# A decoder layer on 8 cores: three float32r products or one float32 product, carried scans, joint weight steps and new engine orders

## Chip, cores and metric

The kernel runs on all 8 cores of one Trainium2 chip. No core talks to another. The metric is the device time in microseconds (us) of the slowest core.

## What is computed

A batch of 4 rows of 1024 tokens with 256 features passes through a mixing layer with cumulative sums over the tokens, an attention over the tokens so far and a context of 77, and a feed-forward layer whose inputs and weights are rounded to a 4-bit grid in blocks of 16. Cut to what matters:

```python
Q = x @ WQ.T; K = x @ WK.T; invQ = Q @ Winv.T; invK = K @ Winv.T
z = jnp.cumsum(x, axis=1) / counts
fwd_r = Q @ V_b * jnp.cumsum(K @ W_b, axis=1)
inv_r = jnp.cumsum(invK @ V_b, axis=1) * (invQ @ W_b)
tri_r = Q @ V_t * jnp.cumsum(K @ W_t, axis=1) * (z @ X_t)
out = (sum_fwd + alpha_bi * sum_inv + alpha_tri * sum_tri) / counts   # x U.T, + counts * bias
...
normed = rmsnorm(hidden); v_pool = concat([normed, context])
attn = softmax(mask(normed @ q_w.T @ (v_pool @ k_w.T).T * scale))
alpha = sigmoid(hidden @ gate_w.T + gate_b)
h = (1 - alpha) * hidden + alpha * (attn @ v_pool)
...
scale = max(abs(block of 16)) / 6; q = nearest grid value of x / scale, times scale
y = q(silu(q(x) @ q(w_gate).T) * (q(x) @ q(w_up).T)) @ q(w_down).T
```

Each layer is applied to a layer norm of x and added to x.

## The kernel before

Two cores share a batch row. Both compute the mixing layer for all 8 tiles of 128 tokens (h is a half of four tiles, p a pair of two), and each then takes one tile of every pair: four slots s = 0 to 3. Each engine runs its own list of calls, written out by hand at the end of its block; semaphores order them. A wait holds everything behind it in its engine's list.

Products whose operands don't come as they are from memory go through `mm_parts` (lines 931 to 936): both operands are split into a high part, rounded to float32r by ScalarE (`copy`, line 609), and a low part, the rest, made by VectorE (`low`, line 1272). Three products, high by high, high by low and low by high, are summed in PSUM. This is done in `project` (line 974), `queries`, `gate`, `logits` and `gate_up` (line 1148). Other products are plain float32: the mixing product `make_y` (ranks by `out_w` at line 1031, and a one-row product of counts and bias at line 1033), attention values (line 1124), `down` (line 1174), and the transposes (line 959 and others).

Mixing: `project` makes eight banks of PSUM, `scan` (line 1354) sums over the tokens of a half, with `pair_sums_of`, `carry_on` and `offsets_of` (lines 1380, 1381) carrying the sums from pair to pair; `products` (line 1388) multiplies by the other factor; `trilinear` (line 1403, VectorE) and `add_ranks` (line 414, GpSimd) make the ranks for `make_y`. `x1_tile` (line 1410) adds the result to X.

Attention, per slot: `logits`, `maximum`, `exp_slot`, `turn_prob`, `turned_copy`, `values`, `mix_slot` (VectorE), then on GpSimd `gate_mixed`, `add_hid` and `x2_slot`. A power of minus one half for each norm is made on GpSimd (lines 391, 420, 465).

Weights of the feed-forward layer come in 12 pieces q (8 for gate and up, 4 for down) of 352 or 384 columns per partition. Each piece passes `w_maxima` (VectorE, line 1519), `w_scales_of` (lines 1523, 1524), `w_inverses` (line 1528), `w_scale` (GpSimd, line 445), `w_square` and `w_floor` (ScalarE), `w_add` and `w_subtract` (GpSimd, lines 450, 455), `w_rescaled` (GpSimd for five pieces, line 461; VectorE for seven, line 1534), `w_turned_of` (VectorE, line 1547), and for gate and up `weights_high` and `w_low_of`. x and h pass the same steps per slot. `gate_up` of slot 0 waits for the low parts of all eight pieces. `last_sum` (line 1590) adds the down projection to X, and SyncE stores it.

## Time and profile before

| | |
|---|---|
| Time, median of 3 runs | 144.41 us (144.31 to 145.12) |
| Profiled execution: span of its slowest core | 143.0 us (cores 137.7 to 143.0) |
| TensorE busy | 119.2 us, 514 matmul records |
| VectorE busy | 115.5 us, 326 instructions |
| GpSimd busy | 92.8 us, 125 instructions |
| ScalarE busy | 67.7 us, 159 instructions |

The span runs from the first to the last instruction of a core; the time of a run holds what lies around it too. A float32 product leaves two records in the trace, a float32r product or a float32 transpose one. Records of TensorE overlap, since products are pipelined, so the cost of one in a row of many is the distance between starts. The line of granted clock gives tenths of full speed. DVE is VectorE, ACT ScalarE, POOL GpSimd, PEld the weight load of TensorE.

### The profile page before, as it was taken

How to read it: one execution, taken by the hardware profiler on the slowest of the kernel's cores; microseconds unless marked ns; L12 is line 12 of the kernel's file. 1: busy time of each engine (PE TensorE's matmuls, PEld its weight loads, DVE VectorE, ACT ScalarE, POOL GpSimd, SP SyncE). 2: the span in 40 equal slices, each digit the busy share in tenths (PEclk: the TensorE clock that was granted, in tenths of full speed). 3: DMA queues.
4: the chain of work that ended last, by engine and by line, in shares of the span. 5: the costliest groups of instructions: out<-in, count | busy, mean ns of one | idle time of the engine just before them, and what ended most of it. 6: DMA issues, size and time to landing. Idle time of an engine off the chain costs nothing.

```text
span 143.0 us, 1924 instructions; the slowest of 8 cores (137.7 to 143.0 us)
## 1 busy us (share of the span) xinstructions
PE 119.2 (83%) x514; PEld 89.1 (62%) x514; DVE 115.5 (81%) x326; ACT 67.7 (47%) x159; POOL 92.8 (65%) x125
## 2 busy tenths in 40 slices
PE   4339899998599999899899986792899996499892
PEld 1039675574244864699699864680688674388771
DVE  0274999999999947478999999998939999978811
ACT  3024664521320053337798785374454757228420
POOL 5060349577645386279969968996975999485620
PEclk9999999999855577558999999999559999879999
DMA  3699995000000000000000000000000000001111
GB/s 94 156 360 330 319 308 190 0 0 0 5 0 2 0 2 0 0 2 5 0 0 0 0 0 0 0 5 0 2 0 0 0 0 0 0 0 44 37 37 37
DMA packets 3366, 6.91 MB, mean 48 GB/s; under 512 B 461, under 2 KB 1946, under 8 KB 3228
## 3 DMA queue, kind: packets, MB, share of 16 engines
q1 hardware_dynamic: 3356, 6.80, 15.1%
q8 instruction: 4, 0.07, 0.2%
q14 instruction: 6, 0.05, 0.1%
HBM read 6.27 MB, written 0.52 MB: 48 GB/s over the span
## 4 chain that ended last, share of the span: by engine, by line
DVE 38%; PE 36%; issue 9%; DMA 5%; POOL 4%; ACT 4%; SPq 1%; POOLq 0%; DVEq 0%; ACTq 0%
DMA early<-rank_weights 5%; PE ps L1174 5%; PE ps L1033 5%; PE ps L1031 5%; PE ps L934 4%; PE ps L936 3%; PE ps L935 3%; DVE by_rank L1403 3%; DVE w_scales L1519 3%; PE ps L1001 3%; DVE nT_low_parts L1272 2%; DVE w_turned L1547 2%; PE ps L959 2%; DVE gate_up_low L1272 2%; DVE nbias L1464 2%
## 5 line engine op out<-in xcount | busy, mean ns | idle before, releaser
L1174 PE MATMUL ps<-wd,hqT 128*128 128x256 f32 x48 | 13.0, 428 | 2.9 <-issue 2.3
L445 POOL TENSOR_TENSOR raw<-raw,w_scales 128x352 f32<-128x352 f32 (+1 forms) x12 | 9.9, 835 | 8.4 <-DVE w_scales L1528 6.8
L1174 PEld LDWEIGHTS ps<-wd,hqT 128*128 128x128 f32 x48 | 10.0, 214 | 5.4 <-issue 2.8
L934 PE MATMUL ps<-gate_up_high,early_high 128*128 128x512 f32 (+1 forms) x24 | 10.9, 454 | 2.5 <-DVE early_low L1272 2.5
L450 POOL TENSOR_TENSOR raw<-raw,w_rounder 128x352 f32<-128x352 f32 (+1 forms) x12 | 11.3, 952 | 1.2 <-ACT w_rounder L609 1.2
L455 POOL TENSOR_TENSOR raw<-raw,w_rounder 128x352 f32<-128x352 f32 (+1 forms) x12 | 12.0, 1006 | 0.1
L488 POOL TENSOR_TENSOR early<-early,by_rank 128x256 f32<-128x256 f32 (+2 forms) x8 | 7.7, 974 | 5.2 <-ACT by_rank L609 5.2
L736 ACT ACTIVATE w_rounder<-raw 128x352 bf16<-128x352 f32 (+1 forms) x12 | 6.0, 499 | 10.3 <-POOL raw L455 5.6
L420 POOL TENSOR_TENSOR powers<-powers_in,minus_half 128x2 f32<-128x2 f32 x8 | 5.4, 694 | 8.0 <-DVE powers_in L1427 8.0
L935 PE MATMUL ps<-gate_up_low,early_high 128*128 128x512 f32 (+1 forms) x24 | 10.0, 417 | 0.0
L936 PE MATMUL ps<-gate_up_high,early_low 128*128 128x512 f32 (+1 forms) x24 | 10.0, 416 | 0.0
L1277 DVE BATCH_NORM_STATS2 st<-X 128x6 f32<-128x256 f32 x8 | 2.9, 418 | 8.6 <-DMA X<-x_tiles 8.5
L1031 PE MATMUL ps<-out_w,by_rank 128*128 128x256 f32 x16 | 7.9, 589 | 2.2 <-DVE by_rank L1403 2.2
L934 PE MATMUL ps<-nT_high_parts,early_high 128*128 128x512 f32 (+2 forms) x24 | 9.3, 388 | 0.1
L1124 PE MATMUL ps<-V,probT 128*128 128x256 f32 x40 | 9.3, 379 | 0.0
L936 PE MATMUL ps<-nT_high_parts,early_low 128*128 128x512 f32 (+2 forms) x24 | 9.0, 377 | 0.0
L935 PE MATMUL ps<-nT_low_parts,early_high 128*128 128x512 f32 (+2 forms) x24 | 9.0, 377 | 0.0
L391 POOL TENSOR_TENSOR rstd<-var_eps,minus_half 128x2 f32<-128x2 f32 x4 | 2.7, 703 | 9.2 <-DVE var_eps L1288 9.2
L1124 PEld LDWEIGHTS ps<-V,probT 128*128 128x128 f32 x40 | 7.6, 189 | 1.1
L1033 PE MATMUL ps<-bias_row,prob 1*128 1x256 f32 x16 | 7.9, 584 | 0.0
L959 PE MATMUL ps<-ident,nrm 128*128 128x128 f32 x32 | 6.9, 370 | 1.0 <-ACT nrm L667 1.0
L934 PEld LDWEIGHTS ps<-gate_up_high,early_high 128*128 128x128 f32 x24 | 5.2, 216 | 3.8 <-DVE early_low L1272 3.1
(172 smaller groups left out, 380.6 us busy)
## 6 DMA issues: line engine op xcount, KB each, us to landing
raw<-ffn_weights SPq DMA_DIRECT2D x2, 704.0 KB, 11.8
early<-attention_weights SPq DMA_DIRECT2D x1, 1024.0 KB, 10.3
...
```

The source lines that it names most:

```text
L445: g.tensor_tensor(blocks(r), blocks(r), wide(piece_scales(3, q)), ALU.mult).then_inc(w_scaled, 1)
L450: g.tensor_tensor(r, r, m, ALU.add).then_inc(w_added, 1)
L455: g.tensor_tensor(r, r, m, ALU.subtract).then_inc(w_rounded, 1)
L488: g.tensor_tensor(h_part(ht, s, c), h_part(hy, s, c), h_part(h_rounder, s, c), ALU.add).then_inc(h_added, 1)
L934: mm(o, wh, mh, start=start, stop=False, **kw)
L935: mm(o, wh, ml, start=False, stop=False, **kw)
L936: return mm(o, wl, mh, start=False, stop=stop, **kw)
L959: last = turn(ps[:, bank, (k * 2 + t) * P:(k * 2 + t + 1) * P], nrm[:, 2 * p + t, k * P:(k + 1) * P], ident[:])
L1031: mm(o, ranks[:, t * P:(t + 1) * P], out_w[:], start=True, stop=False)
L1033: mm(o, count_row[:, t * P:(t + 1) * P], bias_row[:], start=False, stop=True).then_inc(y_made, 1)
L1124: last = mm(ps[:, PV_BANK, 0:D], probT[:, s % 2, m, :], V[:, m - 1, :], start=False, stop=(m == 2 * s + 2))
L1174: last = mm(ps[:, DOWN_BANK, 0:D], hqT[:, s % 2, k * P:(k + 1) * P], wd[:, k * D:(k + 1) * D], start=(k == 0), stop=(k == KI - 1))
```

## The change

- Products: `mm_parts` is gone. Each group of three float32r products becomes one float32 product, and with it all high and low parts go, on ScalarE, VectorE and GpSimd. The one-row product of counts and bias becomes a float32r product of 128 rows, whose bias row is kept as a high and a low row (`bias_rows`, `bias_low_row` on VectorE).
- Scans: one running sum per factor over all 1024 tokens, the second half starting from the last value of the first. Pair sums and carries go. The products and the sum and the product of the ranks read PSUM for one operand; `add_ranks` moves from GpSimd to VectorE.
- The gate: ScalarE adds the hidden rows to X as it scales them (`add_hidden`, scale one more than the power), VectorE multiplies the mixed rows, kept in PSUM, by the gate (`gate_mixed`), and GpSimd adds that product to X.
- Weights: maxima, scales, inverses, squares, floors and transposes run over joints of two pieces; all rescaling is on GpSimd. The rounder ring holds two joints.
- Constants of VectorE's small scales come from columns in SBUF instead of immediates. The scales and inverses of h lie in PSUM (bank 7). The two powers of a pair are one GpSimd instruction; the first norm's powers are made in three groups.
- Down projections alternate between two banks. Buffers that shared space have their own.
- DMAs: the inverse counts are loaded ahead of the second half of X, the counts twice behind it, after a wait for GpSimd's clearing of their rows.
- The lists of all engines have new orders. On GpSimd `pad_h`, the clearing and `masks` (which waits for the columns) stand ahead of the first powers.

```diff
+
+        counts = sb("counts", [P, S], F32R)
 
         def by_k(t):
             return t.rearrange("p (k n) -> p k n", k=KD)
...
+        nT = sb("nT", [P, KD, S])
+        sums = sb("sums", [P, 2, S + 1])
+        offsets = sb("offsets", [P, 2, PAIRS, 2])
+        invz = sb("invz", [P, 2, HTOK])
+        ranks = sb("ranks", [P, S])
+
...
+                if h == 1:
+                    pe.wait_ge(xnT_copied, 4)
+                mm(ps[R:2 * R, 4 * h + F_BANK + 1, :], ones_row[:], inv_row[:, half_cols(h)], start=True, stop=True).then_inc(inv_spread, 1)
...
                 for k in range(KD):
-                    w = slice(t * P, t * P + m)
-                    last = mm_parts(ps[0:m, 4 * h + t, :], (proj_h[:, k, w], proj_l[:, k, w]),
-                                    (nT_h[:, k, c], nT_l[:, k, c]), start=(k == 0), stop=(k == KD - 1))
-                if t == 3:
-
-                    pe.wait_ge(in_count_rows, 32)
-                    last = mm(ps[R:2 * R, 4 * h + t, :], ones_row[:], inv_row[:, c], start=True, stop=True)
+                    last = mm(ps[0:m, 4 * h + t, :], proj[:, k, t * P:t * P + m], nT[:, k, half_cols(h)],
+                              start=(k == 0), stop=(k == KD - 1))
                 last.then_inc(projected, 1)
...
                     mm(o, ranks[:, t * P:(t + 1) * P], out_w[:], start=True, stop=False)
-
-                    mm(o, count_row[:, t * P:(t + 1) * P], bias_row[:], start=False, stop=True).then_inc(y_made, 1)
+                    last = mm(o, counts[:, t * P:(t + 1) * P], bias_rows[:], start=False, stop=True)
+                last.then_inc(y_made, 1)
...
+                    last = mm(ps[:, c, 0:2 * n].rearrange("p (t n) -> p t n", t=2), xqT[:, s, k, :],
+                              gate_up_w[:, :, k, lo:lo + n], start=(k == 0), stop=(k == KD - 1))
                 last.then_inc(gate_up_made, 1)
...
+            load(inv_row, d_count_rows[0:1, :], in_inv_row)
             load(X[:, HALF:TILES, :], d_x[:, HALF:TILES, :], in_x[2])
+            sp.wait_ge(c_counts, 1)
+            load(counts_in[0:1, :], d_count_rows[1:2, :], in_counts)
+            load(counts_in[TURN:TURN + 1, :], d_count_rows[1:2, :], in_counts)
             load_raw(0)
...
-            def gate_weights_low():
-                pool.wait_ge(gwT_high, 1)
-                g.tensor_tensor(gwT_l, gwT, gwT_h.bitcast(F32), ALU.subtract).then_inc(gwT_low, 1)
...
-                c = slice(2 * p, 2 * p + 2)
-                pool.wait_ge(powers_ready[n], p + 1)
-                g.tensor_tensor(powers[:, n, c], powers_in[:, n, c], minus_half[:], ALU.pow).then_inc(powers_made[n], 1)
...
+            def powers_of(p):
+                pool.wait_ge(powers_ready, 2 * p + 2)
+                g.tensor_tensor(powers[:, p].rearrange("p n t -> p (n t)"), powers_in[:, p].rearrange("p n t -> p (n t)"),
+                                minus_half[:, 0:4], ALU.pow).then_inc(powers_made, 1)
...
-            def add_hid(s):
-                pool.wait_ge(hid_made, s + 1)
-                pool.wait_ge(nrm_made, s + 1)
-                g.tensor_tensor(X[:, own(s), :], X[:, own(s), :], hid[:, s, :], ALU.add).then_inc(hid_added, 1)
-
-            def gate_mixed(s):
-                pool.wait_ge(alpha_made, s + 1)
-                pool.wait_ge(mixed, s + 1)
-                g.tensor_tensor(hid[:, s, :], hid[:, s, :], th[:, s, :], ALU.mult).then_inc(gated, 1)
-
             def x2_slot(s):
                 pool.wait_ge(gated, s + 1)
-                pool.wait_ge(hid_added, s + 1)
-                g.tensor_tensor(X[:, own(s), :], X[:, own(s), :], hid[:, s, :], ALU.add).then_inc(x2_made, 1)
+                pool.wait_ge(xh_added, s + 1)
+                x = X[:, own(s), :]
+                g.tensor_tensor(x, x, th[:, s, :], ALU.add).then_inc(x2_made, 1)
...
+                pool.wait_ge(w_rounder_made, q // 2 + 1)
+                g.tensor_tensor(piece(q), piece(q), piece_rounder(q), ALU.add).then_inc(w_added, 1)
 
             def w_subtract(q):
                 pool.wait_ge(w_added, q + 1)
-                r, m = piece(raw, q), w_rounder[:, q % W_RING, 0:PIECES[q][1]]
-                g.tensor_tensor(r, r, m, ALU.subtract).then_inc(w_rounded, 1)
+                g.tensor_tensor(piece(q), piece(q), piece_rounder(q), ALU.subtract).then_inc(w_rounded, 1)
...
-            rstd1_pair(0)
-            rstd1_pair(1)
+            pad_h()
+            clear_counts()
             masks()
-            rstd1_pair(2)
-            rstd1_pair(3)
+            rstd1_group(0)
+            rstd1_group(1)
+            rstd1_group(2)
             w_scale(0)
             w_scale(1)
-            gate_weights_low()
...
             w_add(8)
-            add_hid(1)
-            rstd3_slot(0)
+            w_subtract(8)
             w_add(9)
-            w_subtract(8)
             w_subtract(9)
-            values(7)
-            gate_mixed(1)
+            w_add(10)
+            w_subtract(10)
+            w_add(11)
+            w_subtract(11)
             x2_slot(1)
-            add_hid(2)
...
+            def add_hidden(s):
+                act.wait_ge(one_more_made, s + 1)
+                act.wait_ge(hid_made, s + 1)
+                act.wait_ge(nrm_made, own(s) + 1)
+                shifted(X[:, own(s), :], own(s), one_more[:, s:s + 1], shift2[:, s, 1, 1:2]).then_inc(xh_added, 1)
...
+            spread_inverse_counts(0)
+            make_proj_w(0)
+            make_proj_w(1)
             turn_xn(0)
             turn_xn(1)
-            make_proj_w()
-            turn_xn(2)
-            turn_xn(3)
...
+            turn_xn(2)
+            turn_xn(3)
             make_out_w()
             project(1, 0)
+            make_kctx()
+            make_y(0)
+            make_y(1)
+            make_ctx_keys()
+            spread_inverse_counts(1)
             project(1, 1)
             project(1, 2)
             project(1, 3)
-            make_kctx()
-            make_y(0)
-            make_y(1)
             make_att()
-            make_ctx_keys()
-            make_y(2)
-            make_y(3)
             turn_nrm(0)
             turn_nrm(1)
+            make_y(2)
+            queries(0)
+            make_y(3)
+            logits(0)
             gate(0)
-            queries(0)
+            gate(1)
             turn_nrm(2)
-            gate(1)
-            logits(0)
+            logits(1)
             turn_nrm(3)
-            logits(1)
             gate(2)
             gate(3)
...
-                if h == 0 and w == 0:
-                    ve.wait_ge(c_ident, 1)
-                v.tensor_tensor_scan(sums[:, h, w, :], reset[:], ps[:, 4 * h + 2 * w, :], 0.0, ALU.mult, ALU.add).then_inc(scanned, 1)
...
+                ve.wait_ge(projected, 4 * h + w + 1)
+                if h == 0:
+                    ve.wait_ge(c_cols, 1)
+                    start = 0.0
+                else:
+                    ve.wait_ge(scanned, w + 1)
+                    start = sums[:, w, HTOK:HTOK + 1]
+                v.tensor_tensor_scan(sums[:, w, 1 + h * HTOK:1 + (h + 1) * HTOK], ones_col[:].broadcast_to([P, HTOK]), ps[:, 4 * h + w, :],
+                                     start, ALU.mult, ALU.add).then_inc(scanned, 1)
...
+                    v.tensor_scalar(offsets[:, w, s, :], ends[:, 0::2 * P], ends[:, P:P + 1], col(COL_OWN_EARLIER), ALU.subtract,
+                                    ALU.mult).then_inc(offsets_made, 1)
...
+                    out = invz[:, h, c] if w else factor[:, c]
+                    last = v.scalar_tensor_tensor(out, sums[:, w, 1 + t * P:1 + (t + 1) * P], offsets[:, w, t // 2, 1 - t % 2:2 - t % 2],
+                                                  factor[:, c], ALU.add, ALU.mult)
+                last.then_inc(products_made, 1)
...
-                ve.wait_ge(fwd_made, h + 1)
-                ve.wait_ge(invz_made, h + 1)
-                v.tensor_tensor(ranks[R:2 * R, h * HTOK:(h + 1) * HTOK], fwd[R:2 * R, h, :], invz[R:2 * R, h, :],
+                ve.wait_ge(products_made, 2 * h + 2)
+                v.tensor_tensor(ranks[R:2 * R, half_cols(h)], ps[R:2 * R, 4 * h + F_BANK, :], invz[R:2 * R, h, :],
                                 ALU.mult).then_inc(ranks_multiplied, 1)
 
+            def add_ranks(h):
+                ve.wait_ge(products_made, 2 * h + 2)
+                v.tensor_tensor(ranks[0:R, half_cols(h)], ps[0:R, 4 * h + F_BANK, :], invz[0:R, h, :],
+                                ALU.add).then_inc(ranks_added, 1)
...
-                v.tensor_scalar(powers_in[:, 0, c], mv2[:, c, 1], 1.0 + RMS_EPS, LN_EPS * RMS_EPS, ALU.mult, ALU.add).then_inc(powers_ready[0], 1)
-                v.tensor_scalar(powers_in[:, 1, c], mv2[:, c, 1], LN_EPS, None, ALU.add).then_inc(powers_ready[1], 1)
...
+                v.tensor_scalar(powers_in[:, p, 0, :], mv2[:, c, 1], c_rms, c_rms_eps, ALU.mult, ALU.add).then_inc(powers_ready, 1)
+                v.tensor_scalar(powers_in[:, p, 1, :], mv2[:, c, 1], c_eps, None, ALU.add).then_inc(powers_ready, 1)
...
+            def hidden_scales(s):
+                ve.wait_ge(powers_made, s + 1)
+                r = powers[:, s, 1, 1:2]
+                v.tensor_scalar(shift2[:, s, 1, 1:2], mv2[:, own(s), 0:1], r, -1.0, ALU.mult, ALU.mult).then_inc(shift2_hid, 1)
+                v.tensor_scalar(gate_scale[:, s:s + 1], powers_in[:, s, 0, 1:2], powers[:, s, 0, 1:2], r, ALU.mult, ALU.mult).then_inc(gate_scaled, 1)
+                v.tensor_scalar(one_more[:, s:s + 1], r, ones_col[:], None, ALU.add).then_inc(one_more_made, 1)
...
-                v.scalar_tensor_tensor(hid[:, s, :], ps[:, PV_BANK, 0:D], rinv[:, s:s + 1], hid[:, s, :], ALU.mult, ALU.subtract).then_inc(mixed, 1)
+                ve.wait_ge(hid_made, s + 1)
+                v.scalar_tensor_tensor(pv(), pv(), rinv[:, s:s + 1], hid[:, s, :], ALU.mult, ALU.subtract).then_inc(mixed, 1)
+
+            def gate_mixed(s):
+                ve.wait_ge(mixed, s + 1)
+                ve.wait_ge(alpha_made, s + 1)
+                v.tensor_tensor(th[:, s, :], th[:, s, :], pv(), ALU.mult).then_inc(gated, 1)
...
-                v.scalar_tensor_tensor(shift3[:, s:s + 1], mv3[:, s, 0:1], -1.0, rstd3[:, s:s + 1], ALU.mult, ALU.mult).then_inc(shift3_made, 1)
+                v.tensor_scalar(shift3[:, s:s + 1], mv3[:, s, 0:1], rstd3[:, s:s + 1], -1.0, ALU.mult, ALU.mult).then_inc(shift3_made, 1)
...
-                v.tensor_scalar(piece_scales(2, q), piece_scales(0, q), TIE_DOWN / FP4_TOP, SCALE_FLOOR, ALU.mult, ALU.max).then_inc(w_scale_made, 1)
-                v.tensor_scalar(piece_scales(1, q), piece_scales(0, q), 1.0 / FP4_TOP, SCALE_FLOOR, ALU.mult, ALU.max).then_inc(w_scale_made, 1)
...
+                v.tensor_scalar(joint_scales(2, j), joint_scales(0, j), c_tie, c_floor, ALU.mult, ALU.max).then_inc(w_scale_made, 1)
+                v.tensor_scalar(joint_scales(1, j), joint_scales(0, j), c_sixth, c_floor, ALU.mult, ALU.max).then_inc(w_scale_made, 1)
...
-            def w_rescaled(q):
-                ve.wait_ge(w_rounded, q + 1)
-                ve.wait_ge(w_scale_made, 2 * q + 2)
-                r = piece(raw, q)
-                v.tensor_tensor(blocks(r), blocks(r), wide(piece_scales(1, q)), ALU.mult).then_inc(w_quant, 1)
...
+                turned = wgu[:, lo:lo + n] if j < GATE_UP_JOINTS else wd[:, lo - 2 * KD * I:lo - 2 * KD * I + n]
+                v.transpose(turned, joint(j)).then_inc(w_turn, 1)
...
+                v.tensor_scalar(h_part_table(0, s, c), h_part_max(s, c), c_sixth, c_floor, ALU.mult, ALU.max).then_inc(h_scale_made, 1)
...
-                v.tensor_tensor(blocks(h_part(hq, s, c)), blocks(h_part(ht, s, c)), wide(h_part_scales(1, s, c)), ALU.mult).then_inc(hq_made, 1)
+                v.tensor_tensor(blocks(h_part(hq, s, c)), blocks(h_part(ht, s, c)), wide(h_part_table(0, s, c)), ALU.mult).then_inc(hq_made, 1)
```

## Rows read from the trace of the kernel before

**Rows 1.** The page: busy shares, and the granted clock in 40 slices of the span.

```profile
PE 119.2 (83%) x514; PEld 89.1 (62%) x514; DVE 115.5 (81%) x326; ACT 67.7 (47%) x159; POOL 92.8 (65%) x125
...
PEclk9999999999855577558999999999559999879999
```

**Rows 2.** Busy time by stretch: start:end, length, each engine busy (instructions), clock, DMA share, GB/s.

```profile
18.60:37.50 18.90, 16.56 (x70) 10.48 (x69) 18.84 (x48) 6.72 (x15) 14.21 (x17) 1.00 0.25 83
36.00:38.00 2.00, 0.49 (x2) 0.30 (x2) 1.97 (x2) 0.00 (x0) 2.00 (x3) 1.00 0.00 0
40.00:52.00 12.00, 12.00 (x29) 7.40 (x28) 11.21 (x39) 2.41 (x6) 6.15 (x7) 0.50 0.00 1
55.40:65.60 10.20, 9.55 (x38) 7.88 (x39) 6.60 (x28) 4.34 (x9) 5.28 (x9) 0.51 0.00 1
66.00:99.80 33.80, 28.43 (x167) 23.72 (x166) 32.93 (x87) 23.60 (x59) 29.43 (x36) 1.00 0.00 1
100.00:106.00 6.00, 5.45 (x13) 4.18 (x14) 4.14 (x13) 2.80 (x5) 4.66 (x7) 0.50 0.01 1
124.00:127.00 3.00, 3.00 (x8) 2.37 (x8) 3.00 (x11) 1.56 (x4) 1.73 (x2) 0.50 0.00 0
128.00:140.40 12.40, 11.74 (x61) 9.56 (x59) 7.28 (x22) 5.85 (x16) 5.56 (x9) 1.00 0.10 34
```

**Rows 3.** Timeline of TensorE: start us, busy us, line, operation, tiles, count.

```profile
20.07 0.39 PE L934 MATMUL ps<-nT_high_parts,early_high 128*128 128x512 f32 x1
20.30 0.39 PE L935 MATMUL ps<-nT_low_parts,early_high 128*128 128x512 f32 x1
...
24.27 1.07 PE L980 MATMUL ps<-prob,ones_row 1*64 1x512 f32 x2
...
34.15 1.12 PE L1010 MATMUL ps<-early 128*128 128x77 f32 x8
...
52.76 0.70 PE L1031 MATMUL ps<-out_w,by_rank 128*128 128x256 f32 x2
53.39 0.69 PE L1033 MATMUL ps<-bias_row,prob 1*128 1x256 f32 x2
...
67.49 0.66 PE L959 MATMUL ps<-ident,nrm 128*128 128x128 f32 x4
67.91 0.28 PE L934 MATMUL ps<-ctx_keys_h,nT_high_parts 128*128 128x78 f32 x1
...
137.60 2.83 PE L1174 MATMUL ps<-wd,hqT 128*128 128x256 f32 x12
```

**Rows 4.** Groups of VectorE by line and shape: busy us, mean ns of one.

```profile
L1403 DVE TENSOR_TENSOR by_rank<-by_rank 64x512 f32<-64x512 f32 x2 | 6.4, 3176 | 0.1
...
L1299 DVE TENSOR_SCALAR nrm<-X,mv,rstd 128x256 f32<-128x256 f32 x4 | 1.6, 416 | 0.5 <-POOL rstd L391 0.5
```

**Rows 5.** Busy time of VectorE in the whole span: line 1272, then line 1534.

```profile
0.00:143.00 143.00, 16.09 (x30) 0.88 0.15 48
...
0.00:143.00 143.00, 6.08 (x7) 0.88 0.15 48
```

**Rows 6.** Timeline of VectorE: start us, busy us, line, operation, tiles.

```profile
19.31 0.17 DVE L1524 TENSOR_SCALAR w_scales<-w_scales 128x22 f32<-128x22 f32 x1
...
23.50 0.90 DVE L1524 TENSOR_SCALAR w_scales<-w_scales 128x22 f32<-128x22 f32 x1
...
33.28 4.08 DVE L1403 TENSOR_TENSOR by_rank<-by_rank 64x512 f32<-64x512 f32 x1
...
140.47 0.42 DVE L1590 TENSOR_TENSOR X<-ps,X 128x256 f32<-128x256 f32 x1 [3.01 <-PE ps L1174]
```

**Rows 7.** Groups of GpSimd by line and shape.

```profile
L455 POOL TENSOR_TENSOR raw<-raw,w_rounder 128x352 f32<-128x352 f32 x8 | 7.5, 949 | 0.0
...
L461 POOL TENSOR_TENSOR raw<-raw,w_scales 128x352 f32<-128x352 f32 x5 | 4.3, 873 | 0.0
...
L440 POOL TENSOR_TENSOR X<-X,hid 128x256 f32<-128x256 f32 x4 | 3.4, 841 | 0.2
```

1268 lines of the change are left out of this document (542 added, 726 removed).

## Prediction

> **What bounds the kernel now.** I read the page's busy shares and clock line first, then busy time by stretch, then the timelines of TensorE and VectorE, then the groups by shape. The shares name two engines, TensorE at 83% and VectorE at 81% [rows 1], and the stretches show that they take turns. In 18.6 to 37.5 us VectorE is busy for 18.84 of 18.90 us while TensorE ends its projections early; in 66 to 99.8 us VectorE has 32.93 of 33.80 us and TensorE 28.43 [rows 2]. There VectorE sets the pace. In 40 to 52 us TensorE is busy all the time, at a granted clock of 0.50, its 1.2 GHz level; the other stretches at about half clock are 55.4 to 65.6, 100 to 106 and 124 to 127 us. Together that is 31.2 us in which only half the work of the 2.4 GHz level is done, so some 15.6 us of the span are clock [rows 2]. The first and the third came after TensorE had been short of work (0.49 us busy in 36 to 38 us) [rows 2], behind the trilinear product of VectorE, which alone runs from 33.28 to 37.36 us [rows 6].
>
> VectorE's time is partly waiting inside instructions. The same 22-element scale takes 0.17 us at 19.31 us and 0.90 us at 23.50 us [rows 6], and the product of 64x512 takes 3.18 us on average [rows 4] where GpSimd is busy. Both read and write SBUF only, and GpSimd was at work beside them.
>
> **The change part by part.** The profiled execution has a span of 143.0 us; the median of the timed runs is 144.41, so 1.4 us are added to a span to make a time. The largest edit is on TensorE: each group of three float32r products (high by high, low by high, high by low) becomes one float32 product. I price TensorE's whole new queue at full clock.
>
> A float32 product of 256 columns is two records; twelve records take 2.83 us in the last down projection, so one product is 0.47 us. For 512 columns no row of a full-rate float32 product exists. I scale by columns to 0.93 us (an estimate from that row); the upper bound is the count row spread over 64 partitions, 1.07 us for one product. 384 columns make 0.70 us the same way. The context products of 77 columns are eight records in 1.12 us, 0.28 us each, and four transposes take 0.42 us, as the next instruction starts at 67.91 [rows 3]. A float32r product of 512 columns starts 0.23 us after the one before it, so a group of three costs 0.69 us today [rows 3]. Each such place becomes 0.24 us dearer, 9.1 us over the 38 places of 512 columns and about 13 us with the 12 of 384 and the 18 of 256. By itself this edit makes TensorE slower; it buys the removal of all low parts.
>
> The queue from the first projection on, in us: projections 16 x 0.93 = 14.9; gate and up 16 x 0.93 + 8 x 0.70 = 20.5; logits 6 x 0.93 + 4 x 0.70 + 2 x 0.47 + 8 x 0.28 and four masks of 0.12 = 12.0; gate 3.8, queries 3.8, attention values 24 x 0.46 = 10.9, down 24 x 0.47 = 11.3; attention weights 1.9, mixing weights 1.9, context keys 2.2, spread counts 0.9; transposes 8.7. The mixing product y is 0.63 us for the ranks and 0.63 for the bias today [rows 3]; the bias becomes one float32r product of 256 columns, half of the 0.23, so y is 8 x 0.75 = 5.9. Sum: 98.8 us.
>
> It starts where it starts now, at 18.6 us, where the first stretch is cut [rows 2]. The inner product, the spread of the inverse counts (which waits for one more DMA ahead of the projection weights) and the moved transposes fill the time in which TensorE waits for copies, and the low parts of the projection weights fall away from that path; GpSimd now waits for the columns in its masks before the first power, with the first transposes and ScalarE's first normalisation queued behind it, but the transposes themselves now come after the projection weights, which hides it. If that cover fails, up to 2 us are lost. I take 18.3 us. The last sum starts 2.5 us before the end of the span [rows 6], and that stays. So without any wait and at 2.4 GHz throughout: 18.3 + 98.8 + 2.5 = 119.6 us.
>
> *VectorE.* The low parts go: 16.1 us in 30 instructions; seven rescalings go to GpSimd, 6.1 us [rows 5]. The trilinear product reads PSUM for one operand, and the sum of the ranks comes to it: 4 instructions of about 0.6 us for the 6.4 us of today [rows 4]. The gated product comes, 4 x 0.4. That leaves at most 115.5 - 16.1 - 6.1 - 6.4 + 2.4 + 1.6 = 90.9 us, even if every wait inside an instruction stays. One scan carried on by its initial value drops the pair sums and carries; joint steps halve the counts of the weight work. VectorE is no longer the bound: ranks of the first half need two scans, four offsets, eight products and two combinations behind the projections, and come at about 28 us instead of 37.4 [rows 6], while TensorE still has mixing weights and the next projection to do. That cover is why the dip at 36 us should not return.
>
> Small scales now take their constants as columns of SBUF instead of immediates, and the tables of h lie in PSUM. A scale of 256 columns with column operands takes 416 ns [rows 4], and a two-operand sum of 256 takes 0.42 us [rows 6]: both one element at a time. The Trainium skill, "SBUF — State Buffer", section "SBUF: two separate sides", says that VectorE in a two-port mode, or with two SBUF inputs, and GpSimd take one port pair as an exclusive lock for a whole instruction. The rows above agree (0.17 against 0.90 us for one shape); by that rule the rewritten operations would not wait, and VectorE would end near 75 us instead of 91, which changes nothing of TensorE's sum.
>
> *GpSimd.* Eight of its 128x256 operations (the hidden rows added, the gated product) go at 0.84 us, the two rank sums and one low part go (about 3.8), four of the powers (2.7), and seven rescalings come at 0.87 to 0.95: 92.8 - 13.2 + 6.4 = 86.0 us [rows 1, 7]. Its order matters more than its sum. Gate and up need the fourth joint rescaled. TensorE's queue ahead of them is 98.8 less 35.1 (gate and up, h transposed, down, x transposed), so it gets there at 18.3 + 63.7 = 82 us. GpSimd's queue up to that joint holds about 55 us of work (eight pieces in full, four steps of about 0.87 each, scales, additions and subtractions of the other four, eight value rows, powers, three x2, one x), begins at about 22 us when the first joint has its inverses, and has some 4 us of waits for rounders and powers: 81 to 82 us. The two meet. Behind the first x2 slot stand eight add and subtract steps of the down weights, about 8 us, and x2 of slot 1 is queued behind them; TensorE has logits 3 and values 1 in that time.
>
> *ScalarE.* It loses the high parts of the weights (4 us) and gains four additions of the hidden rows (the same activation scaled by one more than the power). At 47% [rows 1] this costs nothing; without that cover it would be 4 x 0.5 us ahead of the transposed copies.
>
> **Waits and clock.** In 128 to 140.4 us, where TensorE is the main engine, it is idle for 0.66 of 12.4 us [rows 2]. At that share 98.8 us bring 5.2 us of waits. For the clock I take one spell like that of 100 to 106 us [rows 2], which costs half of itself, 3.1 us. Then 119.6 + 5.2 + 3.1 = 127.9 us of span and 129.3 us of time; I say 129.
>
> **The rivals.**
>
> *GpSimd or the chain through it becomes the bound.* For it: 86 us of work that starts only when the first inverses are there, and joint steps whose rounder comes only after two pieces are scaled. Against it: it has idle time in most stretches of today. If it is 6 us late for the fourth joint, gate and up start at 89, and the time is 135.
>
> *The locks stay,* because the form with column operands does wait: 90.9 us of VectorE on short chains, 4 us more, 133.
>
> *The clock is as low as before.* Float32 rows alone did not raise it: 40 to 52 us are 100% busy and at 0.50 [rows 2]. If the same 31.2 us are spent low, 15.6 us replace my 3.1: 141.8. Against it: the one-row bias products of that stretch are gone, and so is the idle time ahead of it.
>
> *Slower than before: the denser float32 work runs at the low level for most of the middle.* From 126.2 us (119.6 + 5.2 + 1.4) it takes 18.2 us of clock loss to reach 144.4, so it decides from 36.4 us at the low level on. With 48 us low, the time is 150. For it: 13 us more of TensorE work, all of it float32. Against it: 1.00 was granted in all of 66 to 99.8 us at 84% busy [rows 2]. The Trainium skill, "TensorE: Matmul & The Clock Gate", Part 1, says that a die falls to 13/16 of the clock once three of its cores run dense matmuls; by it 98.8 us would be 121.6 and the time about 149. No row here shows that level.
>
> **How the numbers follow.** TensorE-bound as summed, 124 to 134 us: 0.56. GpSimd bound, 135: 0.14. Locks stay, 133: 0.08. Clock as before, 142: 0.10. Slower, 150: 0.12. The measurement can tell about 0.5% from no change; a result within that has 0.02, taken from the case between. The low end has no waits beyond 1 us and no spell: 122. The high end takes in the clock case: 142. Faster 0.86, same 0.02, slower 0.12.
>
> **What would show it.** Right: TensorE above 85% busy and VectorE below 65%; ranks of half 0 made before 30 us; no TensorE idle over 1 us in 19 to 115 us; a small scale on VectorE near 0.17 us throughout; gate and up starting at 84 to 88 us. Wrong: float32 products of 512 columns well above 0.93 us at full clock (at 1.07 the sum grows by 5.3 us); a fourth joint later than TensorE's values of slot 3; granted clock at 0.50 for more than 12 us.

## The result, and the profile after

The changed kernel takes 131.19 us (median of 4 runs, 131.09 to 131.32) where the kernel before took 144.72 on the same chip: a ratio of 0.908, 95% interval 0.905 to 0.912. The prediction was 129.0, range 122 to 142, with 0.56 on the case "TensorE-bound as summed, 124 to 134 us". The number fell into that case. Its mechanism did not: the experiments below take 7.3 and 9.8 us of work from TensorE and gain 1 us at most, while 3.8 us less on VectorE gain 3. All times, ratios and core spans are taken from each kernel's faster runs; the left-out ones lie over 1.5% above its fastest or have one die slowed at a lower granted clock.

The page of the changed kernel, its slowest core (2): busy shares, granted clock in 40 slices, and the shares of the chain that ended last ([rows 1] before):

```profile
PE 110.9 (86%) x430; PEld 72.6 (56%) x430; DVE 91.3 (71%) x254; ACT 63.4 (49%) x135; POOL 81.1 (63%) x123
...
PEclk9975569999959999689999999999999999999999
...
DVE 41%; PE 27%; issue 10%; ACT 9%; DMA 5%; POOL 5%; SPq 1%; DVEq 0%; POOLq 0%; ACTq 0%
```

TensorE is busy for 8.3 us less than before, VectorE for 24.2 us less, GpSimd for 11.7 less. TensorE has the largest share, 86%, as predicted; but of the chain that ended last VectorE has 41% and TensorE 27% (38% and 36% in the kernel before). The share of busy time and the share of the chain name two different engines, and the experiments side with the chain.

Core 7 has the same span, 129.0 us, and a single low stretch of the clock, so I read stages there. (Cores 2, 5 and 6 of this run have more low stretches and a mean clock of 0.934; core 2 has one from about 9 to 18 us. Their spans are 129.0, 128.9 and 128.5 us, no longer than those of the others.) Busy time by stretch, columns as in [rows 2]:

```profile
19.50:31.60 12.10, 12.07 (x36) 5.29 (x36) 9.96 (x23) 5.45 (x10) 5.80 (x8) 1.00 0.42 152
31.60:34.50 2.90, 0.00 (x0) 0.00 (x0) 2.80 (x7) 0.00 (x0) 2.45 (x4) 0.95 0.00 0
34.50:41.00 6.50, 6.45 (x22) 5.76 (x23) 4.94 (x11) 1.77 (x3) 2.59 (x4) 0.50 0.01 3
41.00:49.20 8.20, 8.20 (x25) 3.64 (x25) 7.15 (x27) 2.58 (x6) 4.50 (x5) 1.00 0.00 1
49.20:53.00 3.80, 2.16 (x13) 1.50 (x12) 3.73 (x12) 2.87 (x7) 3.68 (x5) 1.00 0.00 0
53.00:58.20 5.20, 4.91 (x27) 4.47 (x28) 5.10 (x14) 3.77 (x7) 2.65 (x4) 1.00 0.00 0
58.20:69.00 10.80, 8.14 (x40) 5.53 (x39) 8.51 (x31) 6.83 (x16) 10.10 (x13) 1.00 0.00 1
69.00:92.50 23.50, 22.33 (x107) 16.82 (x106) 13.51 (x33) 16.46 (x35) 20.66 (x29) 1.00 0.00 1
92.50:109.30 16.80, 16.80 (x48) 7.98 (x46) 15.68 (x36) 9.75 (x23) 12.02 (x17) 1.00 0.00 1
109.30:126.30 17.00, 16.39 (x81) 12.81 (x80) 11.23 (x36) 8.92 (x23) 10.19 (x14) 1.00 0.07 24
```

Four things are to be seen. From 31.6 to 34.5 us TensorE does nothing while VectorE is busy. From 34.5 to 41 us the granted clock is 0.50, and nowhere else. From 49.2 to 58.2 us VectorE is busy for 8.83 of 9.0 us, TensorE for 7.07. And from 92.5 to 109.3 us both are all but full, 16.80 and 15.68 of 16.8 us: a share cannot tell which of the two leads.

Timeline of TensorE on the same core (start us, busy us, line, operation, tiles, count; what ended the idle time in brackets), the rows that answer to [rows 3] and the idle spells:

```profile
19.48 7.28 PE L939 MATMUL ps<-nT,proj 128*128 128x512 f32 x16 [0.74 <-ACT nT L604]
26.69 1.09 PE L915 MATMUL ps<-ident,nrm 128*128 128x128 f32 x8
...
34.55 1.96 PE L970 MATMUL ps<-ctxT,att_in 128*128 128x77 f32 x8 [2.98 <-DVE bias_rows L1267]
...
51.73 0.66 PE L915 MATMUL ps<-ident,nrm 128*128 128x128 f32 x4 [1.03 <-ACT nrm L607]
...
56.19 0.59 PE L993 MATMUL ps<-out_w,ranks 128*128 128x256 f32 x2
...
56.74 0.59 PE L993 MATMUL ps<-out_w,ranks 128*128 128x256 f32 x2
...
62.16 0.66 PE L915 MATMUL ps<-ident,nrm 128*128 128x128 f32 x4 [1.56 <-ACT nrm L607]
...
92.66 3.60 PE L1112 MATMUL ps<-wgu,xqT 128*128 128x512 f32 x8
96.09 0.38 PE L1100 MATMUL ps<-ident,xu 128*128 128x128 f32 x2
...
122.74 3.62 PE L1140 MATMUL ps<-wd,hqT 128*128 128x256 f32 x16
```

The first projection starts at 19.5 us (18.6 before), gate and up start at 92.7, and the last down product ends at 126.4 us, where the last sum starts (140.5 before, [rows 6]). On the kernel before gate and up started at 100.55 us, by its timeline of TensorE:

```profile
100.55 0.80 PE L934 MATMUL ps<-gate_up_high,early_high 128*128 128x512 f32 x1 [2.33 <-DVE early_low L1272]
```

So about 8 us came off ahead of gate and up and 6 us behind.

### The profile page after: what moved, and what is told of

The parts are those of the page before. It is cut to its first block, busy times and chain, and to the rows that moved or that the text cites. A ratio compares the mean times of both kernels' runs of the same rounds, so it can differ in the third digit from the quotient of the medians.

```text
span 129.0 us, 1659 instructions; the slowest of 8 cores (128.0 to 129.0 us)
## 1 busy us (share of the span) xinstructions
PE 110.9 (86%) x430; PEld 72.6 (56%) x430; DVE 91.3 (71%) x254; ACT 63.4 (49%) x135; POOL 81.1 (63%) x123
## 4 chain that ended last, share of the span: by engine, by line
DVE 41%; PE 27%; issue 10%; ACT 9%; DMA 5%; POOL 5%; SPq 1%; DVEq 0%; POOLq 0%; ACTq 0%
PE ps L1140 8%; DMA rkq<-rank_weights 5%; PE ps L908 4%; DVE sums L1284 3%; DVE w_scales L1418 3%; DVE X L1322 2%; DVE st L1327 2%; PE ps L1088 2%; ACT prob L692 2%; DVE w_scales L1423 2%; PE ps L1127 2%; PE ps L899 2%; DVE x_scales L1402 2%; PE ps L939 2%; DVE invz L1305 2%
## 5 line engine op out<-in xcount | busy, mean ns | idle before, releaser
L1112 PE MATMUL ps<-wgu,xqT 128*128 128x512 f32 (+1 forms) x48 | 19.7, 557 | 0.0
L451 POOL TENSOR_TENSOR raw<-raw,w_scales 128x352 f32<-128x352 f32 (+1 forms) x12 | 9.5, 806 | 13.2 <-DVE w_scales L1428 13.2
L939 PE MATMUL ps<-nT,proj 128*128 128x512 f32 (+1 forms) x32 | 14.8, 605 | 0.7 <-ACT nT L604 0.7
L1112 PEld LDWEIGHTS ps<-wgu,xqT 128*128 128x128 f32 x48 | 8.8, 190 | 7.6 <-issue 5.7
L939 PEld LDWEIGHTS ps<-nT,proj 128*128 128x128 f32 (+1 forms) x32 | 5.2, 176 | 9.2 <-issue 8.2
L464 POOL TENSOR_TENSOR raw<-raw,w_scales 128x352 f32<-128x352 f32 (+1 forms) x12 | 9.7, 822 | 0.1
L1053 PE MATMUL ps<-nT,q_sb 128*128 128x512 f32 (+2 forms) x24 | 9.4, 529 | 0.0
L491 POOL TENSOR_TENSOR ht<-hy,h_rounder 128x256 f32<-128x256 f32 (+2 forms) x8 | 6.8, 854 | 2.3 <-ACT h_rounder L604 2.3
L993 PE MATMUL ps<-out_w,ranks 128*128 128x256 f32 x16 | 6.8, 524 | 0.9 <-DVE ranks L1311 0.9
L712 ACT ACTIVATE w_rounder<-raw 128x704 bf16<-128x704 f32 (+1 forms) x6 | 4.8, 804 | 4.4 <-POOL raw L451 4.0
L496 POOL TENSOR_TENSOR ht<-ht,h_rounder 128x256 f32<-128x256 f32 (+2 forms) x8 | 6.8, 854 | 0.3
## 6 DMA issues: line engine op xcount, KB each, us to landing
y_tiles<-X SPq DMA_DIRECT2D x4, 128.0 KB, 1.9
```

Of the source, the lines that this page charges most:

```text
L451: g.tensor_tensor(blocks(piece(q)), blocks(piece(q)), wide(piece_scales(3, q)), ALU.mult).then_inc(w_scaled, 1)
L464: g.tensor_tensor(blocks(piece(q)), blocks(piece(q)), wide(piece_scales(1, q)), ALU.mult).then_inc(w_quant, 1)
L491: g.tensor_tensor(h_part(ht, s, c), h_part(hy, s, c), h_part(h_rounder, s, c), ALU.add).then_inc(h_added, 1)
L496: g.tensor_tensor(t, t, h_part(h_rounder, s, c), ALU.subtract).then_inc(h_rounded, 1)
L939: last = mm(ps[0:m, 4 * h + t, :], proj[:, k, t * P:t * P + m], nT[:, k, half_cols(h)], start=(k == 0), stop=(k == KD - 1))
L993: mm(o, ranks[:, t * P:(t + 1) * P], out_w[:], start=True, stop=False)
```

## The experiments

Each group of four ran on one chip beside the kernel before: the `b_no_low` group on the first, the `a_half_gate_up` group on the second, the `a_same` group on the third. The changed kernel was measured for the result and, as a_same, on the third chip, so differences of under 1 us against it in the other two groups could be the chip's. The last column is the median span over all cores of the runs used.

| kernel | us | median core span | runs used |
|---|---|---|---|
| before, first chip | 144.1 | 140.4 | 5 of 7 |
| before, second chip | 145.5 | 141.0 | 2 of 7 |
| before, third chip | 144.2 | 140.2 | 10 of 13 |
| b_no_low | 142.4 | 133.2 (cores not held, see below) | 2 of 4 |
| b_no_low_f32 | 135.5 | 132.2 | 3 of 4 |
| a_bias_early | 129.8 | 126.7 | 4 of 4 |
| a_half_project | 130.6 | 127.5 | 4 of 4 |
| a_half_gate_up | 132.5 | 129.1 | 3 of 6 |
| a_rescale_dve | 133.7 | 131.0 | 3 of 4 |
| a_imm | 128.3 | 125.9 | 4 of 4 |
| a_gate_pool | 134.0 | 130.6 | 3 of 4 |
| b_f32 | 143.4 | 139.7 | 9 of 10 |
| changed kernel, and a_same | 131.2, 131.6 | 128.7, 128.6 | 4 of 4 each |
| a_imm_bias | 129.0 | 125.8 | 2 of 4 |
| a_best | 128.3 | 125.3 | 2 of 4 |

The theories. T: TensorE's queue, as the prediction summed it, sets the end. V: VectorE's list sets the pace, as before but shorter. C: the gain is the clock's, which the three-product work holds down.

**The corners of the largest edit, on the kernel before.** `b_no_low` takes VectorE's subtractions away (only their signals to the other engines stay) and keeps three products:

```diff
             def low(o, whole, high):
-                return v.tensor_tensor(o, whole, high.bitcast(F32), ALU.subtract)
+                class Signal:
+                    def then_inc(self, sem, n):
+                        v.sem_inc(sem, n)
+                return Signal()
...
-                mm(o, wh, ml, start=False, stop=False, **kw)
-                return mm(o, wl, mh, start=False, stop=stop, **kw)
+                mm(o, wh, mh, start=False, stop=False, **kw)
+                return mm(o, wh, mh, start=False, stop=stop, **kw)
```

> The kernel before without its low parts: VectorE issues none of the 30 subtractions (16.1 us) and TensorE's three float32r products all read the high parts, so its records stay as they are and the result loses the low parts. If VectorE's relief is what the change brings, this alone comes near the changed kernel: VectorE no longer holds TensorE up, the idle time before the low stretches goes, 131 to 134 us. If the clock of the kernel before belongs to its three-product work and not to its waits, the 31 us at half clock stay and it is 139 to 142 us. If VectorE only hid behind TensorE, 143 to 145 us.

`b_no_low_f32` has one float32 product in the place of the three:

```diff
-                mm(o, wh, mh, start=start, stop=False, **kw)
-                mm(o, wh, ml, start=False, stop=False, **kw)
-                return mm(o, wl, mh, start=False, stop=stop, **kw)
+                return mm(o, wh.bitcast(F32), mh.bitcast(F32), start=start, stop=stop, **kw)
```

> The kernel before without low parts and with one float32 product (of the high parts) in place of each group of three; the result loses the low parts. Against b_no_low only TensorE's products differ. By the prices of the prediction (0.93 against 0.69 us for 512 columns, 13 us over all places) TensorE gets longer: 137 to 145 us, above b_no_low by up to 13. If the three products cost more than the records say, or the clock is higher with fewer products, it is at or below b_no_low: 130 to 134 us.

`b_f32` has that product too, and VectorE still makes the low parts, which nobody reads:

> The kernel before with its low parts still made by VectorE, but with one float32 product (of the high parts) in place of each group of three. It is the fourth corner beside the kernel before, b_no_low (142.7 us) and b_no_low_f32 (135.9 us). If the kind of product is what lowers the clock, and the gain of 6.9 us between those two holds without VectorE's relief, the low spells go here too: 137 to 140 us. If VectorE's 16.1 us are then the bound in 18 to 37 and 66 to 100 us, the gain is smaller: 141 to 144 us. By the prediction, which had the three products 0.24 us cheaper at each place and the clock tied to idle time before a stretch, it is 145 us or more.

Measured: 142.4, 135.5 and 143.4 us. Either half alone brings 1 to 2 us, both bring 8.6 (the ratio of b_f32 to the kernel before is 0.995, 0.991 to 0.999; that of b_no_low is 0.987, 0.973 to 1.002). For b_no_low the cores of its profiled run (span, mean granted clock) tell why:

```profile
core 0: 139.8 us, clock 0.787
core 1: 138.6 us, clock 0.776
core 2: 133.0 us, clock 0.936
core 3: 136.4 us, clock 0.925
...
core 7: 134.5 us, clock 0.937
```

And busy time from 62 to 112 us, on core 2 and then on core 0:

```profile
62.00:112.00 50.00, 43.62 (x230) 34.85 (x228) 45.89 (x107) 34.62 (x84) 45.60 (x55) 1.00 0.00 0
```

```profile
62.00:112.00 50.00, 48.66 (x240) 41.46 (x239) 40.86 (x116) 34.52 (x84) 42.99 (x57) 0.80 0.00 1
```

With most of VectorE's low parts gone, TensorE of core 0 is busy for 48.7 of 50 us at a clock of 0.80; on core 2 it is busy for 43.6 us at 1.00. I call cores like 0 held. The held cores of this run end at 138.6 to 139.8 us, the others at 133.0 to 136.4. Each of the four runs of b_no_low had between two and six held cores, with a mean clock of 0.77 to 0.81, always in pairs (0 with 1, 2 with 3, 4 with 5). In the four runs of b_no_low_f32 no core was below 0.93. The Trainium skill, "TensorE: Matmul & The Clock Gate", Part 1, says that a die drops to 13/16 of its clock once three of its cores run dense matmuls. The level is here, 0.80 to 0.81 from 62 to 112 us on all four held cores; the extent is not, since cores 0 and 1 were held and cores 2 and 3 of the same die were not.

The prediction feared this level from the float32 work. On this chip it came with the three float32r products: in 4 of 4 runs of b_no_low and 2 of 7 of the kernel before, and in none of 12 of the three kernels with float32 products. That is a tendency, not a rule: on the other two chips pairs of cores with a mean clock of 0.81 to 0.90 came in 9 of 40 runs with float32 products, and pairs at 0.77 to 0.79 in 5 of 20 of the kernel before. b_no_low also gives TensorE high parts where low parts were; whether those values matter to the clock was not tested.

On cores that were not held, the low parts are worth 7.2 us (140.4 to 133.2; 6.5 if the cores of all four runs of b_no_low are taken) and the kind of product 0.5 to 1.0 us (140.2 to 139.7 with the low parts kept, 133.2 to 132.2 without). So V holds for what the core spans show. The time of the slowest core, 142.4, is that of a held core in every run, so what b_no_low takes with no core held is not known, and C, for that core, is neither shown nor refuted. T as the prediction put it for b_f32 (145 us or more) is wrong. Each product did get dearer (0.90 against 0.69 us, below), yet the kernel did not get longer: of the chain that ended last VectorE has 58% and TensorE 14% in b_f32, and its cores' mean clock is 0.94 to 0.96 where the kernel before had 0.88 to 0.94. The rest of the change (scans, PSUM operands, joints, orders) brings another 3.5 us of core span, 132.2 to 128.7; it was not taken apart further.

**Is TensorE the bound in the changed kernel?** `a_half_project` and `a_half_gate_up` leave out the second block of 128 features of the projections, and of gate and up:

```diff
-                for k in range(KD):
+                for k in range(1):
```

> The changed kernel with half of each projection left out (the second block of 128 features): 8 of 16 products of 512 columns, 7.3 us of TensorE in 20 to 47 us, and VectorE's work as it was. TensorE's queue sets the end: 124 us. VectorE sets the pace there: TensorE waits longer for it instead, 129 to 131 us.

> The changed kernel with half of gate and up left out (the second block of 128 features): 12 of 24 products, some 9.8 us of TensorE's 19.7 there, the rest as it was. If TensorE's queue alone sets the end from 92 us on, 121.4 us. If VectorE, busy for 15.7 of the 16.8 us from 92.5 to 109.3, is right behind it, little comes off: 128 to 130 us.

Measured: 130.6 and 132.5 us, against 131.2 to 131.6. Half the projections gave 0.6 to 1.0 us, half of gate and up nothing. T expected 124 and 121.4. The stretch from 92 to 114 us, in the changed kernel (core 7) and then in a_half_gate_up (core 4):

```profile
92.00:114.00 22.00, 21.39 (x66) 10.66 (x65) 20.21 (x51) 13.89 (x33) 16.90 (x22) 1.00 0.00 1
```

```profile
92.00:114.00 22.00, 15.59 (x44) 6.74 (x42) 20.21 (x51) 13.78 (x32) 17.00 (x21) 0.92 0.00 1
```

TensorE is busy 5.8 us less and VectorE's column is the same to the last digit, 20.21 of 22 us. The clock took back part of what was removed. Six cores of the profiled run of a_half_gate_up have a mean clock of 0.960 against the 0.973 of most cores of the changed kernel, over 129 us some 1.7 us of work at full clock, and their spans are 128.0 to 129.2 us: of the 9.8 us removed, nothing came off, and the clock cannot account for that. In a_half_project the mean clocks are 0.90 to 0.95, which is 3 to 9 us, so there the times alone do not refute T; the waits below do. The pieces of the chain of waits of the changed kernel in that stretch (core 7; start us, us, what) show how it goes:

```profile
87.60 0.51 DVE ps L1373
...
89.70 0.68 DVE xy L1413
...
91.35 0.67 POOL xy L473
...
94.00 0.98 DVE wd L1434
...
99.21 0.89 DVE h_max L1446
...
102.61 0.90 DVE hy L1464
103.53 0.80 ACT h_rounder L750
...
106.81 1.53 POOL ht L496
108.37 0.90 DVE hq L1471
...
112.87 0.89 DVE hq L1471
113.81 0.33 PE ps L1127
```

From 87.6 us, when the third slot's values are mixed, to 113.8 us it runs through VectorE, ScalarE and GpSimd, scaling, rounding and transposing x, the down weights and h. No product of gate and up is on it. TensorE is full there because its work fits into the time, not because the time is its own. Behind 113.8 us the chain is TensorE's to the last sum. In a_half_project (slowest core, 6) the wait for `bias_rows` took 5.14 us where it took 2.98:

```profile
34.99 1.32 PE L970 MATMUL ps<-ctxT,att_in 128*128 128x77 f32 x5 [5.14 <-DVE bias_rows L1267]
```

The five projections ahead of it had lost some 4.5 us (five times 0.90), and 2.2 of them were waited for at that one place. The next waits, for normalised rows, are 2.35 and 1.16 us where the changed kernel has 0 and 1.03 (51.73 above). The transposes at 62.16 us in the changed kernel start at 62.17 here: by then nothing was left, on this core, of what had been removed.

**A wait moved, and the clock.** `a_bias_early` makes the low row of the bias ahead of a maximum, scales and inverses:

```diff
             add_ranks(0)
+            bias_low_row()
             w_maxima(2)
             w_scales_of(2)
             w_inverses(2)
-            bias_low_row()
```

> The changed kernel with the low row of the bias made right behind the two rank operations, ahead of a weight maximum, its scales and inverses (three steps moved behind it). TensorE's wait of 3.0 us at 32.2 us shrinks to about 0.7. If TensorE's queue sets the end as the prediction summed it, 2.3 us come off, and if the idle time is also why the clock falls at 34.5 to 41 us, another 3.2: 125.5 to 129 us. If VectorE sets the pace from 22 to 58 us, its list is as long as before, the ranks of the second half stay at 53 us, and the time is 130.3 to 131.3.

Measured: 129.8 us, 1.4 to 1.8 less; core spans 2.0 less. Between the two ranges. TensorE's idle spells of that kernel on core 0, and busy time by stretch:

```profile
32.02 1.09 PE L970 MATMUL ps<-ctxT,att_in 128*128 128x77 f32 x8 [0.77 <-DVE bias_rows L1267]
...
47.37 0.70 PE L915 MATMUL ps<-ident,nrm 128*128 128x128 f32 x4 [2.75 <-ACT nrm L607]
```

```profile
32.00:44.60 12.60, 12.58 (x50) 7.37 (x50) 12.29 (x30) 3.77 (x7) 7.80 (x10) 1.00 0.01 1
44.60:50.00 5.40, 1.41 (x8) 1.11 (x8) 5.37 (x23) 2.84 (x6) 4.13 (x5) 0.80 0.01 2
50.00:53.00 3.00, 2.55 (x9) 1.83 (x8) 2.94 (x5) 3.00 (x7) 3.00 (x5) 0.50 0.00 0
```

The wait shrank from 2.98 to 0.77 us, and the clock stayed at 1.00 from 32 to 44.6 us, where it had been 0.50 from 34.5 to 41. From 44.6 to 50 us TensorE was idle for 4.0 of 5.4 us, waiting for normalised rows; the clock fell inside that stretch (0.80 is its mean) and was 0.50 until about 54 us. The low stretch follows the idle time when that is moved. V had the second half's ranks stay at 53 us; they were made at 50.7. VectorE, busy for 12.29 of 12.6 us here, had in the changed kernel itself been waiting for TensorE, 1.46 us for the mixing product at 38.8 and 0.88 for a projection at 44.8, and both waits are gone:

```profile
38.84 0.48 DVE L1322 SCALAR_TENSOR_TENSOR X<-ps,cols,X 128x256 f32<-128x256 f32 x1 [1.46 <-PE ps L994]
```

So the two engines had been waiting for each other, and moving one small step ended both waits; TensorE's new wait of 2.75 us stands in front of ranks that come 2.4 us sooner (its mixing product starts at 50.87 us instead of 53.29).

**VectorE's length.** `a_imm` has plain numbers in place of the columns of SBUF:

```diff
-        c_eps, c_rms, c_rms_eps, c_sixth, c_tie, c_floor = (consts[:, i:i + 1] for i in range(6))
+        c_eps, c_rms, c_rms_eps, c_sixth, c_tie, c_floor = LN_EPS, 1.0 + RMS_EPS, LN_EPS * RMS_EPS, 1.0 / FP4_TOP, TIE_DOWN / FP4_TOP, SCALE_FLOOR
```

> The changed kernel with plain numbers in VectorE's small scales and sums in place of columns of SBUF, 30 instructions or so; nothing else differs. If column operands keep an instruction from waiting on GpSimd, as the prediction took from the rows, the small scales of weights that take 0.30 us now take up to 0.9 beside GpSimd, and the time is 132 to 134 us. If they don't (two of the joint scales took 0.89 and 0.82 us beside GpSimd in the changed kernel too), each gets shorter by 0.1 us away from GpSimd and stays at up to 0.9 beside it: 130.3 to 131.3 us.

Measured: 128.3 us, 2.9 to 3.3 less (against the changed kernel on other chips), more than either theory expected; VectorE's busy time fell from 91.3 to 87.5 us. The joint scales in the changed kernel, core 7:

```profile
23.15 0.30 DVE L1423 TENSOR_SCALAR w_scales<-w_scales,consts 128x44 f32<-128x44 f32 x1
...
28.14 0.89 DVE L1424 TENSOR_SCALAR w_scales<-w_scales,consts 128x44 f32<-128x44 f32 x1
```

and in a_imm, on its slowest core:

```profile
24.63 0.18 DVE L1423 TENSOR_SCALAR w_scales<-w_scales 128x44 f32<-128x44 f32 x1
...
28.84 0.67 DVE L1423 TENSOR_SCALAR w_scales<-w_scales 128x44 f32<-128x44 f32 x1
```

Away from GpSimd the form with two columns takes 0.30 us and that with two numbers 0.18. Beside GpSimd both wait, up to 0.89 and 0.67 us in these rows. So columns do not avoid the wait, and cost 0.12 us in each such instruction; some 30 of them would make 3.6 of the 3.8 us. The Trainium skill, "SBUF — State Buffer", section "SBUF: two separate sides", gives the pair of ports to whichever of VectorE, in a two-port mode or with two inputs in SBUF, and GpSimd starts first. That VectorE waits beside GpSimd agrees; what I concluded from it, that column operands would take an instruction out of it, is refuted by 0.89 us at 28.14.

`a_rescale_dve` returns the rescaling of pieces 5 to 11 from GpSimd's list to VectorE's, each in an instruction of its own:

```diff
+            def w_rescaled(q):
+                ve.wait_ge(w_rounded, q + 1)
+                ve.wait_ge(w_scale_made, q // 2 * 2 + 2)
+                v.tensor_tensor(blocks(piece(q)), blocks(piece(q)), wide(piece_scales(1, q)), ALU.mult).then_inc(w_quant_dve, 1)
```

> The changed kernel with the rescaling of weight pieces 5 to 11 back on VectorE, one by one as before: VectorE gets some 6.1 us, GpSimd loses 5.8. If VectorE has room behind TensorE once the ranks are made, as the prediction has it, within 1 us of 131.2. If VectorE's work from 58 us on is nearly as long as TensorE's, or the locks beside GpSimd stretch the seven, 133 to 137 us. If GpSimd was the bound, faster: 128 to 130.

Measured: 133.7 us, 2.1 to 2.5 more, core spans 2.3 more. VectorE was busy 3.8 us longer (95.1 against 91.3), GpSimd 4.1 us shorter. So 3.8 us off VectorE give some 3, and 3.8 us on cost some 2.3. The price is paid late: on core 7 gate and up start at 91.7 us, 1.0 earlier than in the changed kernel, but the first down product at 115.8, 1.3 later, with TensorE waiting 1.07 us for GpSimd's `xu` and 0.54 for VectorE's `hh` in between.

**The gate.** `a_gate_pool` puts the addition of the hidden rows (from ScalarE's list) and the product with the gate (from VectorE's) back on GpSimd; the mixed rows go to SBUF for it:

```diff
+            def add_hid(s):
...
+                x = X[:, own(s), :]
+                g.tensor_tensor(x, x, hid[:, s, :], ALU.add).then_inc(xh_added, 1)
...
+            def gate_mixed(s):
...
+                g.tensor_tensor(hid[:, s, :], hid[:, s, :], th[:, s, :], ALU.mult).then_inc(gated, 1)
```

> The changed kernel with the gate as before: GpSimd adds the hidden rows to X and multiplies the mixed rows by the gate (8 more operations of about 0.73 us, 5.9 us), VectorE and ScalarE lose four each. If TensorE's queue covers it, 131 to 132 us. If GpSimd, which is busy 9 tenths of 58 to 92 us and has weights 6 and 7 rescaled 0.7 us before gate and up start, is the next bound, its later fourth joint moves gate and up: 133 to 137 us.

Measured: 134.0 us, 2.4 to 2.8 more, though VectorE has less to do (89.9 us). TensorE's idle spells at the transposes of x (slowest core):

```profile
90.32 0.44 PE L1115 MATMUL ps<-ident,xu 128*128 128x128 f32 x2 [0.87 <-POOL xu L496]
...
98.92 0.44 PE L1115 MATMUL ps<-ident,xu 128*128 128x128 f32 x2 [0.55 <-POOL xu L496]
...
104.41 0.44 PE L1115 MATMUL ps<-ident,xu 128*128 128x128 f32 x2 [0.32 <-POOL xu L496]
```

GpSimd is the next limit, as the first rival had it: it has 25% of the chain that ended last (5% in the changed kernel), and TensorE waits 0.87, 0.55 and 0.32 us for `xu`, which GpSimd makes. Not all of the loss is in these waits. The first stands in the place of one of 0.82 us for the gated product in the changed kernel (core 7, at 88.7 us); the other two are new. On core 7 of a_gate_pool, with the waits all but the same, gate and up start at the same time as before, 92.7 us, and take longer. On the slowest core, 6, they start 2.1 us later than that; the clock line shows a low stretch between 53 and 60 us there. In the changed kernel the fourth joint's transpose on VectorE (91.09 us, 0.90 long) ends 0.7 us before gate and up start.

**A version that beats both.** `a_imm_bias` joins two edits, `a_best` also clears VectorE's list:

```diff
-            w_turned_of(0)
...
-            w_maxima(4)
...
             query_weights()
-            w_maxima(5)
+            w_maxima(4)
...
             variances2(2)
+            w_turned_of(0)
+            w_maxima(5)
...
             rstd3_slot(0)
+            w_rescaled(6)
+            w_rescaled(7)
```

> The changed kernel as it is, beside the three below on one chip, so that their differences are read against it and not against another chip: 131 to 132 us by every theory.

> The changed kernel with plain numbers in the small scales (a_imm) and the low row of the bias right behind the ranks (a_bias_early). If both shorten the same chain of VectorE up to 58 us, their gains add: 126 to 127.5 us. If they shorten the same wait, no better than the better one: 128 to 129 us.

> As a_imm_bias, and VectorE's list cleared of what is not needed for the second half's ranks and pair 2: the transpose of the first joint and the fifth weight maximum move behind the ranks, the sixth maximum and the scales of that joint behind the tiles of pair 2 (about 1.8 us ahead of the ranks, 1.5 ahead of pair 2); on GpSimd pieces 6 and 7 are rescaled ahead of the eight steps of the down weights, and piece 9 is scaled before the third powers. If VectorE's chain up to 58 us sets the time, 124.5 to 126.5 us. If TensorE's queue or GpSimd takes over, as a_imm_bias, within 0.5 us.

Measured on one chip: 131.6, 129.0 and 128.3 us; core spans 128.6, 125.8, 125.3. The two edits do not add up, since a_imm alone has 125.9 (on the second chip): they shorten the same chain. a_best gets 0.5 us of span more, not the 2.5 that V expected of the chain up to 58 us. Its TensorE is busy for 28.35 of 30 us from 60 to 90 us, at a clock of 1.00; behind it, the shares of its chain that ended last:

```profile
60.00:90.00 30.00, 28.35 (x134) 20.88 (x135) 17.41 (x47) 22.02 (x49) 27.14 (x37) 1.00 0.00 1
...
DVE 40%; PE 20%; POOL 14%; issue 11%; DMA 6%; ACT 5%; SPq 1%; DVEq 0%; POOLq 0%
```

The share points at TensorE once more, and once more the chain does not: from 70.8 to 84.6 us it runs through GpSimd alone, which adds, subtracts and rescales weights and x, and GpSimd's share of it has risen from 5 to 14%. With VectorE's list cleared, GpSimd (27.14 of 30 us busy) leads there. a_best is 3.3 us faster than the changed kernel and 16 us faster than the kernel before (ratio 0.889, 0.880 to 0.897). Against a_imm its gain, 0.5 us of span on another chip, is too small to call.

## Why the prediction held, and where it was wrong

The sum against core 7, term by term:

| term | predicted | measured |
|---|---|---|
| start of the queue | 18.3 | 19.5 |
| work at full clock | 98.8 | 94.2 |
| waits | 5.2 | 9.4 |
| clock | 3.1 | 3.2 |
| tail | 2.5 | 2.7 |
| outside the span | 1.4 | 2.1 |
| time | 129.3 | 131.1 |

TensorE is busy for 97.45 us from 19.5 to 126.3, which leaves 9.4 us of waits; half of the 6.45 us at 0.50 is the 3.2 of the clock; the rest is work. The number is near because two errors of over 4 us have opposite signs.

- *The prices of products.* 512 columns cost 0.90 us in the projections (7.21 us for eight, 19.48 to 26.69) and 0.86 in gate and up (3.43 us for four), not 0.93. The mixing product with its bias costs 0.55 us (56.19 to 56.74), not 0.75. The rank product alone was priced at 0.63 from [rows 3]; why it took longer there, beside the one-row bias products, was not tested.
- *The start.* 1.2 us late. The cover for the moved work before the first projection held only in part.
- *"VectorE is no longer the bound."* This is the step that failed. I compared totals (90.9 us, and 91.3 came) with TensorE's queue. VectorE's list has its work where the chains are: until 58 us and behind 88 us. The ranks of half 0 were made at 31.8 us, not 28: the start was 1.2 us late, and scales and inverses of two joints and a maximum stood among the steps, none of which was in the sum; and `bias_low_row`, behind three more steps, held `make_kctx` and `make_y` for 2.98 us. I had not looked for what is queued ahead of a small step that a big engine waits for.
- *Waits from one stretch.* The share of 128 to 140.4 us, where TensorE led, was carried to stretches where it did not lead.
- *Column operands* do not avoid the wait, and made the kernel 3 us slower than it need be. VectorE's 24.2 us less come from the work that went.
- *Gate and up at 84 to 88 us:* they came at 92.7. Against the 82 us summed, the start is 1.2, the clock 3.2 and the waits 8.7 us (9.4 less the one of 0.61 behind), and the work is 2.4 less. Nearly all waiting lies ahead of gate and up, where the prediction had spread it evenly.
- *The signs named.* TensorE came above 85% busy (86%). VectorE below 65% did not come (71%), nor ranks before 30 us, nor a TensorE without idle spells of over 1 us (2.98, 1.03 and 1.56 above), nor small scales near 0.17 us throughout. GpSimd was busy for 81.1 us, not 86.0.
- *GpSimd meets TensorE at the fourth joint:* they did meet, to within 0.7 us, but at 92 us and not at 82. a_gate_pool shows what more work on GpSimd costs, 2.4 to 2.8 us.
- *The clock.* One spell of 6 us was right in size on core 7, and it follows idle time. On cores 2, 5 and 6 the mean of 0.934 means some 17 us at the low level, more than the 12 us named as a sign of being wrong, and those cores end no later: half of core 2's lies ahead of 18 us. So the added low stretches cost these cores nothing that their spans show. "Float32 rows alone did not raise it" pointed the wrong way: on the first chip cores near 0.80 came in 6 of 11 runs with three float32r products and in none of 12 with float32 ones.
- *By itself this edit makes TensorE slower:* each product, yes (0.90 against 0.69 us), but the kernel no: its core spans got 0.5 to 1.0 us shorter.
